# Transposed rows copied by ScalarE behind attention, and turned between the two samples' scores in the loop

## The edit

Five edits. In the loop, TensorE turns the rows of an earlier pair between the scores of the first and of the second sample, and no longer behind both and behind the turning of x. Behind the loop, ScalarE and not VectorE copies the transposed rows of pair 6. The ranks of pair 5 are counted inside the gate product of pair 6, into bank 7, and no longer ahead of the last transposes into bank 0; VectorE finds their slots behind that product. TensorE's wait for those slots ahead of the first squaring goes. GpSimd does the second-level sums ahead of the second identity sum.

```diff
@@ GpSimd, the rows of the pairs
                 if c == PAIRS - 2:
                     add_identity(2)
-                    add_identity(1)
                     for g in range(3):
                         second_level(g)
+                    add_identity(1)
@@ TensorE, before_texts and round_
                         square_x((0, 1), (6, 7))
-                    if at > 1:
-                        pe.wait_ge(s_yt, q)
-                        turn_xn(e, par, 4)
...
                 score(n, par, k, 0)
+                if k == 0 and at > 1:
+                    pe.wait_ge(s_yt, q)
+                    turn_xn(e, par, 4)
                 score(n, par, k, 1)
@@ TensorE, behind the loop
             turn_xn(PAIRS - 2, 0, 4)
-            pe.wait_ge(s_shifted, n)
-            ranks(PAIRS - 3, 0, RANKS)
             pe.wait_ge(s_probs, n)
...
-            abel_and_gate(PAIRS - 2, (6, 7, 4), q + 1)
+            abel_and_gate(PAIRS - 2, (6, 7, 4), q + 1, PAIRS - 3)
...
             turn_xn(PAIRS - 1, lp, 1)
-            pe.wait_ge(s_slots_ready, PAIRS - 1)
             square(0, 1)
@@ ScalarE, behind the loop
+            def xn_out(c, bank):
+                act.wait_ge(s_xn_tr, c + 1)
+                copy(xnT, ps[:, bank:bank + 2, 0:TP]).then_inc(s_xnT_cp, 1)
+
             pair_loop(act, pair)
             n = 4 * PAIRS
             q = 2 * n - 2
+            xn_out(PAIRS - 2, 4)
             pt_out(q, 0)
...
-            act.wait_ge(s_xn_tr, PAIRS)
-            copy(xnT, ps[:, 1:3, 0:TP]).then_inc(s_xnT_cp, 1)
+            xn_out(PAIRS - 1, 1)
@@ VectorE, behind the loop
-            xn_out(c - 1, 4)
-            find_slots(c - 2, 1, 0, RANKS)
+            dve.wait_ge(s_ag_mm, c)
+            find_slots(c - 2, 1, 7, BESIDE)
             ag_out(c - 1, (6, 7, 4))
```

More of the change, by code:

```diff
@@ L41 @@
 PTW = NQ + NPATCH
-RANKS = PP + 64 + NPATCH
 BESIDE = 272
```

## The program it belongs to

```python
h = concat([patches(x) @ W_tok, txt_w[x_txt]], axis=1)          # 16 x 164 x 256
h = h + attention(layernorm(h))                                 # latent attention, 16 heads, causal
# feed-forward on z = layernorm(h), residual z:
xn = layernorm(z) * ln_gamma + ln_beta
abel = gelu(xn @ abel_w + abel_b)
logits = xn @ moe_gate_w + moe_gate_b                           # 8 experts, the best 2 are taken
moe = weighted sum over the two experts of gelu(xn @ ew1 + eb1) @ ew2 + eb2
for i in range(3): moe = moe @ expm(gens[i])
gate = sigmoid(concat([abel, moe]) @ gc_w + gc_b)
out = h + z + abel * (1 - gate) + moe * gate
```

## Baseline

| | |
|---|---|
| median of 3 runs | 643.82 us (641.94 to 644.6) |
| profiled execution | 644.16 us, span 642.3 us |
| TensorE matmul busy | 564.5 us, 88% of the span |
| VectorE busy | 383.3 us, 60% |
| ScalarE busy | 280.6 us, 44% |
| GpSimd busy | 187.2 us, 29% |
| mean granted TensorE clock | 0.967 of full speed |

### Profiler output for the unedited kernel

How to read it: one execution, slowest core, us unless ns; L and a number is a source line. 1 busy time by engine, 2 the same in 40 slices (tenths; PEclk the granted TensorE clock), 3 DMA queues, 4 the chain that set the end, 5 groups by cost and what they waited for, 6 DMA issues and landing times.

```text
span 642.3 us, 15179 instructions
## 1 busy us (share of the span) xinstructions
PE 564.5 (88%) x4905; PEld 455.1 (71%) x4906; DVE 383.3 (60%) x1029; ACT 280.6 (44%) x682; POOL 187.2 (29%) x193
## 2 busy tenths in 40 slices
PE   4697999898989898998978999999999999994784
PEld 2464676666666675767757788889999999994453
DVE  7647767686877869695893763323333333333486
ACT  1134666464554646563541122444444444442341
POOL 7300223223436363331257370122232222222000
PEclk9797999999999999999996999999999999998698
DMA  8849999400001010100001063467677676673812
GB/s 271 257 141 328 348 349 348 152 1 19 30 0 44 0 44 1 46 3 17 30 1 46 1 249 88 135 206 208 217 212 213 204 219 219 202 215 121 281 64 85
DMA packets 65783, 90.16 MB, mean 140 GB/s; under 512 B 5937, under 2 KB 46865, under 8 KB 65617
## 3 DMA queue, kind: packets, MB, share of 16 engines
q1 hardware_dynamic: 60368, 75.54, 38.6%
q0 software_dynamic: 5376, 14.11, 6.2%
HBM read 51.40 MB, written 38.22 MB: 140 GB/s over the span
## 4 chain that ended last, share of the span: by engine, by line
PE 32%; issue 27%; DVE 19%; ACT 9%; POOL 8%; DMA 3%; SPq 1%; DVEq 0%; POOLq 0%; ACTq 0%
PE ps L639 11%; POOL eod L629 7%; ACT arena L1146 6%; PE ps L804 5%; DMA arena<-in_patches 2%; PE ps L759 2%; PE ps L752 2%; PE ps L745 2%; ACT arena L1182 1%; DVE arena L1857 1%; PE ps L685 1%; DVE arena L1831 1%; DVE ysum L1479 1%; DVE arena L1467 1%; DVE mx L1465 1%
## 5 line engine op out<-in xcount | busy, mean ns | idle before, releaser
L1146 ACT ACTIVATE arena<-ps 128x512 f32<-128x512 f32 (+4 forms) x312 | 138.2, 496 | 211.1 <-PE ps L722 46.2
L1071 PE MATMUL ps<-arena 128*128 128x128 f32 x768 | 93.7, 275 | 0.7 <-ACT arena L1146 0.7
L629 POOL DMA_INDIRECT eod<-arena,backi x48 | 46.6, 970 | 156.1 <-DVE arena L1787 156.1
L1080 PE MATMUL ps<-arena 128*128 x384 | 91.0, 379 | 0.0
L1071 PEld LDWEIGHTS ps<-arena 128*128 128x128 f32 x768 | 89.6, 192 | 1.0 <-ACT arena L1146 1.0
L639 PE MATMUL ps<-arena 128*72 128x256 f32 (+5 forms) x264 | 74.0, 432 | 13.4 <-DMA arena<-in_patches 13.4
L1340 ACT ACTIVATE arena<-ps,eb1T 128x128 f32<-128x128 f32 x192 | 54.9, 368 | 70.2 <-PE ps L1071 70.2
L1787 DVE TENSOR_TENSOR arena<-ps,arena 128x256 f32<-128x256 f32 x48 | 20.4, 424 | 100.7 <-PE ps L1080 100.7
L1080 PEld LDWEIGHTS ps<-arena 128*128 128x128 f32 x384 | 69.1, 190 | 8.0
L639 PEld LDWEIGHTS ps<-arena 128*128 128x128 f32 (+1 forms) x264 | 45.8, 183 | 34.0 <-DMA arena<-in_patches 13.6
L571 POOL DMA_INDIRECT xg<-xrow,slots x48 | 47.1, 981 | 73.8 <-DVE slots L1550 61.2
(11 more groups left out here) (198 smaller groups left out, 874.8 us busy)
## 6 DMA issues: line engine op xcount, KB each, us to landing
arena<-in_ew SPq DMA_DIRECT2D x56, 512.0 KB, 3.7
xg<-blank SPq DMA_DIRECT2D x21, 1088.0 KB, 13.0
arena<-xg SPq DMA_DIRECT2D x48, 136.0 KB, 3.0
arena<-eod SPq DMA_DIRECT2D x8, 512.0 KB
out<-arena SPq DMA_DIRECT2D x16, 128.0 KB
arena<-in_patches SPq DMA_DIRECT2D x1, 1296.0 KB
arena<-eod SPq DMA_DIRECT2D x8, 144.0 KB
arena<-in_eb SPq DMA_DIRECT2D x1, 1024.0 KB, 10.4
```

The costliest lines, as they stand in the source:

```text
L629: pool.indirect_dma_start(out=eod, out_offset=bass.IndirectOffsetOnAxis(ap=backi[:, t:t + 1], axis=0), in_=eo[t % 2], in_offset=None).then ...
L1071: last = pe.matmul(ps[:, 1 + p, m * 128:(m + 1) * 128], w1[p][:, k, m * 128:(m + 1) * 128], tokT[p][:, k, :], start=(k == 0), stop=(k == 1))
L1080: last = pe.matmul(ps[:, 4 + p, 0:D], hidT[p][:, k, :], w, start=(k == 0), stop=(k == 3))
L1146: return act.activation(o, i_, ACT.Copy)
```

## Expected

Bound by TensorE inside the attention loop and, behind it, by a relay between engines. 643.8 less 7.7 us behind attention and 3.0 us in the loop gives 633.1; predicted 633 us, range 629.5 to 637.

## Measured

Run time went down by 1.4%.

The changed kernel takes 634.07 us (median of 4 runs, 633.68 to 635.01) against 643.13 us before: ratio 0.986, 95% interval 0.9834 to 0.9886. The kernel is 9.1 us faster, and its time lies inside the forecast range of 629.5 to 637; the forecast was 633. A second comparison of the same two kernels, made with the experiments, gave 633.53 us against 643.0 us, 9.5 us faster, ratio 0.9854 (0.9822 to 0.9886). The 643.0 us are the median of ten executions; an eleventh, at a granted clock of 0.558, took 948.32 us and is left out.

A forecast was written before the change was run, and what follows sets the result against it.

The forecast's parts named there:

- TensorE's restart: Behind attention: with ScalarE copying the transposed rows from 332.94, TensorE goes on at about 333.8 and not 339.02 us.
- the gain behind attention: From the last transposes to VectorE's bias: the bias is added at 341.2 and not 348.92, gain 7.7 us.
- the loop's speed: Behind attention: TensorE, kept busy, takes 6.73 us from first transposes to the gate product's end, at about 340.5.
- the loop 0.5 us in each of six pairs: Attention loop: rows turned between the samples' scores are ready before VectorE is free, saving 3.0 us in all.
- The prediction's way to a slower kernel: GpSimd's sums delay VectorE some 8 us, later turning of x delays ScalarE: about 648 us; chance of slower 0.02.
- the sum carries the loop's gain whole to the handover: Whole kernel: the loop's 3.0 us and the 7.7 us behind attention both come off 643.8, giving 633.1 us.
- GpSimd's new order: Behind attention: the reordering only keeps GpSimd's second-level sums ahead of their earlier use; no gain of its own given.
- The loss of some 8 us: Behind attention: GpSimd's back-to-back sums hold up VectorE's picking and wide sums by some 8 us, eating the gain there.

## Afterwards

### Why the prediction came out right, and which term missed

The main cause is the handover of one copy. Behind attention TensorE needed the transposed rows out of PSUM before it could turn the last probabilities, and the copy stood last in VectorE's queue, at 338.0 us, while ScalarE was free from 332.9 us. With this copy alone given to ScalarE, the way from the last pair's fourth transposes to the first sum of the matrix polynomials (the end of the relay behind attention) took 17.98 us against 25.28 us in the kernel before, and 17.7 us with all the changes behind attention and the loop of before. In time the copy alone brought 642.06 us down to 638.43 us. Moving the ranks alone changed nothing (642.76 against 642.06 us): TensorE still waited 4.48 us for VectorE's copy.

- The prediction put TensorE's restart at about 333.8 us in the time of the kernel before, 6.9 us after the last pair's fourth transposes, and the gain behind attention at 7.7 us. With the changes behind attention alone and the full clock before them the restart came 6.9 us after these transposes (325.99 to 332.85), and the gain was 7.6 us in that trace and 7.8 us in the profile after, each against the one trace of the kernel before.
- It expected that TensorE, kept busy, would run at the loop's speed: 6.73 us from the first transposes to the end of the gate product. It took 6.7 us in the changed kernel (332.74 to 339.45, where the last matmul of the gate product ends by the timeline), and the eight transposes took 1.06 us and not 1.94 us.
- It gave the loop 0.5 us in each of six pairs, 3.0 us; the traces show 3.5 us in the changed kernel and 3.4 us in another execution of it, and the loop's part alone took the time from 642.06 to 638.19 us. TensorE's wait for the copy fell from 6.1 to 0.6 us, and a part of that is filled by the turning of x, which was not removed but moved behind. The prediction's way to a slower kernel had this delay ScalarE by about 0.7 us a pair. In the first round of a middle pair ScalarE's copy of the turned x did start 3.3 us behind the round's first matmul (214.26 to 217.59) and not 2.4 us (216.57 to 218.96); yet the way from that matmul to the transposes fell from 3.95 to 3.37 us.
- The step that failed is that the sum carries the loop's gain whole to the handover, with nothing between that could take it. In the profiled execution of the changed kernel, a lead of 4.2 us at the start of the last pair was 1.0 us at its end. There the granted clock fell to half (1.2 of 2.4 GHz) at the end of a wait of 1.8 us and stayed there for some 7 us; another execution of the same kernel kept 3.5 us. Measured were 9.1 us and, in the second comparison, 9.5 us, where the sum said 10.7 us.
- The size of the gain behind attention is the less certain term, and that the forecast came within 1.1 us is in part luck. The 7.7 us were read from one execution of the kernel before, in which the granted clock stayed at half for 10.2 us behind attention. With the loop's part alone and with the ranks alone the copy was still VectorE's, and the clock was at half for 6.8 and 3.4 us. From VectorE's first step of the expert picking to the first sum of the polynomials these two took 20.7 and 21.0 us, the kernel before 22.6 us, and the kernel with all the changes behind attention and the loop of before 15.0 us. So the traces put the gain anywhere from 5.7 to 7.6 us. In time these changes brought only 4.4 us (interval 2.1 to 4.7), less than the trace of their fastest execution shows, while the loop's part brought 3.9 us and not 3.0 us. No trace of a slower execution shows where the difference went.
- In the kernel before such a fall in the last pair costs little: VectorE's queue sets when the last transposes start. With the loop's part alone, the fall was there, and TensorE still waited 3.62 us for VectorE. The change takes VectorE off that path, and so the kernel now pays for the fall (3.2 us in its one trace that has it). How many executions have it is open: of the eight traces taken of all kernels here three show it and five do not, and filling the wait with eight more matmuls gained 0.6 us (632.92 against 633.53 us), too little to tell.
- GpSimd's new order (the second-level sums ahead of the second identity sum) was said only to keep its sums ahead of their earlier use. It was not needed: with the copy alone and the old order, the first product was not late. And it had a price. From the start of the picking to VectorE's first wide sum were 5.0 us in the kernel before (329.57 to 334.58) and 7.8 us in the changed one (325.40 to 333.20); the three other traces with the new order have 7.8 us too, the three others with the old order 5.0 us. The loss of some 8 us that the prediction feared from GpSimd's sums was thus 2.8 us, and VectorE's spare time took almost all of it: in the execution of the kernel after with the full clock, it began to find the slots at 337.32, 0.3 us after the gate product had ended at 336.99.

The timeline of that last point, kernel after, profiled execution:

```profile
329.04 2.53 POOL L593 TENSOR_TENSOR arena<-arena 128x512 f32<-128x512 f32 x2
...
329.38 0.97 DVE L1534 CAST chosen<-where 128x6 f32<-128x6 uint32 x1
...
330.38 1.21 DVE L1535 COPY xrow<-chosen 128x3 f32<-128x3 f32 x1
...
331.98 1.28 POOL L593 TENSOR_TENSOR arena<-arena 128x512 f32<-128x512 f32 x1 [0.41 <-ACT arena L1202]
...
332.16 1.12 DVE L1541 TENSOR_TENSOR counts<-counts 128x8 f32<-128x8 f32 x1
```

The three VectorE operations took 0.17 us each in the kernel before, where GpSimd stood still at that time (from 333.1 to 336.4 us). The Trainium skill, page "SBUF — State Buffer", section "SBUF: two separate sides", says that VectorE and GpSimd share a pair of ports, and that of a GpSimd instruction and a VectorE one that needs the pair the first to start holds it until it ends. The trace agrees as far as it goes: each of the three lasts about as long as one GpSimd sum (1.27 us), or somewhat less. Not every small operation was held up: an index search that started at 329.19, beside the first of these sums, took 0.15 us, as in the kernel before.

### What to carry to other kernels

When an engine waits for a copy, look at whose queue the copy stands in, not at how long it takes: 0.84 us of copying cost 3.6 us of the time here (642.06 against 638.43 us) and 7.3 us between one trace without the change and one with it, because it stood behind more than 8 us of VectorE's other work (329.57 to 338.03), and because the idle TensorE then worked on at half its clock. One trace of the kernel before is one execution: what it loses to the clock is not a fixed price. When a slower engine is taken off a path, disturbances that it used to hide begin to count, so compare a gain in several executions and read the granted clock of each trace. And before sums are moved forward on GpSimd, look at what VectorE does at that time.

### What the runs showed of the hardware

The same wait of about 1.8 us in the last pair ended at half the clock in one execution of the kernel after and at the full clock in another; the first lost 3.2 us of its lead in that pair, the second nothing. The Trainium skill, page "TensorE: Matmul & The Clock Gate", section "Part 1: The HAM clock gate", says that the window of the monitor behind the gate is free-running, and that the point at which the clock rises therefore differs from run to run. The two traces show a fall and not a rise; that one execution has it and the other does not fits with this, and shows no more.

Three VectorE operations that took 0.17 us each in the kernel before took 0.97 to 1.21 us while GpSimd's sums of 128x512 ran. One of 128x3 elements (the gap of the two best experts) took 2.53 us in the kernel before and 2.54 us in the changed one, against 0.24 us in a middle pair; three identity sums of GpSimd (2.09 us together) ran beside it, so it lasted longer than any one of them.

The last stage also differs between executions: from the last expert rows to the end of the span were 55.5 us before, 55.2 us after and 54.4 us in the other execution of the kernel after. So 0.8 us of the difference between the two executions of one kernel arose long behind the change.
